# The new tokens' value projection as half units among the cross attention's units

## What was changed

The value projection leaves its place ahead of the cross attention. Its weights become eight half units (blocks) of 128 output columns, computed transposed (weights stationary, 512 tokens moving), and each is put into one stretch of seven units: one in batch 0's keys, two in batch 1's keys and batch 0's values together, and one in each of the keys of batches 2 to 6. A block is copied from PSUM, turned by four transposes and kept in SBUF, so the values' DRAM round trip goes. The last value unit now has the 65 cached rows alone. The new tokens' normalised softmax weights are turned separately into zero-padded pairs of batches. For batches 0 to 5 the turned attended rows are kept in the query's place, and six half tiles later add the new values to them, by a matmul with the identity and one with the weights; batches 6 and 7 add them in the turn itself. The score block of the tail moves to another bank, and ScalarE's copy of the score's lower half goes into the score buffer itself. The diff is cut.

```diff
+def attention_units():
+
+
+    blocks = iter(range(C))
+
+    def stretch(what, b, extra):
+        for u in range(7):
+            yield what, b, u
+            if u == (4 if what == "keys" else 2) and extra:
+                yield "block", None, next(blocks)
+
+    units = list(stretch("keys", 0, True))
+    for s in range(B):
+        if s + 1 < B:
+            units += stretch("keys", s + 1, s < 6)
+        units += stretch("values", s, s == 0)
+    assert next(blocks, None) is None
+    return units
+
+
+ATTENTION = attention_units()
...
+U_WO = U_KEYS0 + len(ATTENTION)
+LATE = 6
+HALVES = {("keys", 7, 3): 0, ("keys", 7, 5): 1, ("values", 6, 0): 2, ("values", 6, 2): 3, ("values", 6, 4): 4,
+          ("values", 7, 1): 5}
...
-            for n in range(8):
-                g, t = n // TT, n % TT
-                pool.wait_ge(evacuated, O_V + n + 1)
-                pool.dma_start(new_v_d[t * P:(t + 1) * P, g * HALF:(g + 1) * HALF],
-                               kvs[:, n % 2, :]).then_inc(kv_stored[n % 2], 16)
...
+            def new_weights(s):
+
+                rows = rows_of_step(s)
+                act.wait_ge(new_p_ready, s + 1)
+                if s == 0:
+                    act.wait_ge(late_p_cleared, 1)
+                elif s >= LATE:
+                    act.wait_ge(late_ready, 2)
+                act.activation(late_p[rows, (s // 2) % 3, rows], ps[rows, NEW_P_BANK, 0:QL], ACT.Copy).then_inc(new_p_copied, 1)
+
+            def attended(s):
+                act.wait_ge(o_ready, s + 1)
+                act.wait_ge(rinv_ready, s + 1)
+                if s > 0:
+                    act.wait_ge(ot_ready, s)
+                else:
+                    for j in range(2):
+                        act.wait_ge(kv_stored[j], 16 * 4)
+                act.activation(O[:, :], ps[:, 6:8, :].rearrange("p a n -> p (a n)"),
+                               ACT.Copy, scale=rinv[:, s % 2:s % 2 + 1]).then_inc(o_norm, 1)
+
+            def turned_copy(s):
+
+                act.wait_ge(ot_ready, s + 1)
+                view = ps[:, 6, :].rearrange("p (c n) -> p c n", c=C)
+                if s < LATE:
+                    act.wait_ge(q_split, s + 1)
+                    act.activation(q[:, s, :, :], view, ACT.Copy).then_inc(early_copied, 1)
+                else:
+                    act.activation(act_hi[:, :, s * QL:(s + 1) * QL], view, ACT.Copy).then_inc(ot_hi_done, 1)
+
+            def late(h):
+                act.wait_ge(late_ready, h + 1)
+                act.activation(half_tile(act_hi, h), ps[:, LATE_BANK, :].rearrange("p (c n) -> p c n", c=4),
+                               ACT.Copy).then_inc(late_hi, 1)
+
+            def block_copy(f):
+                act.wait_ge(block_ready, f + 1)
+                if f > 0:
+                    act.wait_ge(block_turned, f)
+                act.activation(block_t[:, :], ps[:, BLOCK_BANK, :], ACT.Copy).then_inc(block_copied, 1)
+
+            def new_v_copy(f):
+                act.wait_ge(block_turned, f + 1)
+                act.activation(new_v[:, :, f * P:(f + 1) * P], ps[:, NEW_V_BANK, :].rearrange("p (t n) -> p t n", t=TT),
+                               ACT.Copy).then_inc(new_v_copied, 1)
...
+            def weights_lo(s):
+                for h, (a, e) in enumerate(((0, 8), (8, NCH - 1))):
+                    dve.wait_ge(pt_hi_done, 2 * s + h + 1)
+                    dve.tensor_tensor(pt[:, a:e, QL:P], ps[:, 4 + h, 0:(e - a) * QL].rearrange("p (k n) -> p k n", n=QL),
+                                      pt[:, a:e, 0:QL], ALU.subtract).then_inc(pt_split, 1)
+                rows = rows_of_step(s)
+                dve.reciprocal(rinv[:, s % 2:s % 2 + 1], ps[:, 5, SUM_AT:SUM_AT + 1]).then_inc(rinv_ready, 1)
+                dve.wait_ge(rinv_ready, s + 1)
+                dve.tensor_scalar(scaled_ident[rows, :], ident[rows, rows], rinv[rows, s % 2:s % 2 + 1], None,
+                                  ALU.mult).then_inc(scaled_ready, 1)
+
+            def turned_lo(s):
+                n = s - LATE
+                to = (slice(None), slice(None), slice(s * QL, (s + 1) * QL))
+                dve.wait_ge(ot_hi_done, n + 1)
+                dve.tensor_tensor(act_lo[to], ps[:, 6, :].rearrange("p (c n) -> p c n", c=C), act_hi[to],
+                                  ALU.subtract).then_inc(ot_split, 1)
+
+            def late(h):
+                dve.wait_ge(late_hi, h + 1)
+                dve.tensor_tensor(half_tile(act_lo, h), ps[:, LATE_BANK, :].rearrange("p (c n) -> p c n", c=4),
+                                  half_tile(act_hi, h), ALU.subtract).then_inc(late_split, 1)
...
-            projection(U_V, O_V)
...
+            def turn_new_weights(s):
+
+                rows = rows_of_step(s)
+                pe.wait_ge(scaled_ready, s + 1)
+                pe.wait_ge(pt_split, 2 * s + 2)
+                if s + 1 < B:
+                    pe.wait_ge(s_evac, 4 * (s + 1) + 4)
+                pe.matmul(ps[rows, NEW_P_BANK, 0:QL], S[rows, KV:KEYS], scaled_ident[rows, :],
+                          start=True, stop=True).then_inc(new_p_ready, 1)
+
+            def turn_o(s):
+
+                pe.wait_ge(o_norm, s + 1)
+                if s >= LATE:
+                    pe.wait_ge(new_v_copied, C)
+                    pe.wait_ge(new_p_copied, s + 1)
+                rows = rows_of_step(s)
+                for c in range(C):
+                    out = ps[:, 6, c * QL:(c + 1) * QL]
+                    ins = pe.matmul(out, O[:, c * P:(c + 1) * P], twice[:, 0:QL], start=True, stop=(s < LATE))
+                    if s >= LATE:
+                        ins = pe.matmul(out, new_v[:, s // 2, c * P:(c + 1) * P], late_p[:, (s // 2) % 3, rows],
+                                        start=False, stop=True)
+                ins.then_inc(ot_ready, 1)
+
+            def late(h):
+
+                t = h // 2
+                pe.wait_ge(new_v_copied, C)
+                pe.wait_ge(early_copied, 2 * t + 2)
+                pe.wait_ge(new_p_copied, 2 * t + 2)
+                pe.wait_ge(block_copied, C)
+                if h > 0:
+                    pe.wait_ge(late_split, h)
+                for c in range(4):
+                    cc = 4 * (h % 2) + c
+                    out = ps[:, LATE_BANK, c * P:(c + 1) * P]
+                    pe.matmul(out, ident, q[:, 2 * t:2 * t + 2, cc, :], start=True, stop=False)
+                    ins = pe.matmul(out, new_v[:, t, cc * P:(cc + 1) * P], late_p[:, t, :], start=False, stop=True)
+                ins.then_inc(late_ready, 1)
+
+            def value_block(f, k):
+
+                if f == 0:
+                    pe.wait_ge(evacuated, O_QK + 16)
+                else:
+                    pe.wait_ge(block_copied, f)
+                unit_ready(k)
+                for c in range(C):
+                    at = slice(c * P, (c + 1) * P)
+                    ins = three(ps[:, BLOCK_BANK, :], hi[:, k % RING, at], lo[:, k % RING, at],
+                                act_hi[:, c, :], act_lo[:, c, :], c == 0, c == C - 1)
+                ins.then_inc(block_ready, 1)
+
+            def turn_block(f, s):
+
+                pe.wait_ge(block_copied, f + 1)
+                if f > 0:
+                    pe.wait_ge(new_v_copied, f)
+                if s >= 0:
+                    pe.wait_ge(pt_split, 2 * s + 1)
+                for t in range(TT):
+                    ins = pe.transpose(ps[:, NEW_V_BANK, t * P:(t + 1) * P], block_t[:, t * P:(t + 1) * P], ident)
+                ins.then_inc(block_turned, 1)
...
+                for n, (what, b, u) in enumerate(ATTENTION):
+                    k = U_KEYS0 + n
+                    if what == "block":
+                        value_block(u, k)
+                    elif what == "keys":
+                        s = b - 1
+                        if u == 2 and s > 0:
+                            turn_o(s - 1)
+                        if u == 3 and s >= 0:
+                            if turned_blocks:
+                                pe.wait_ge(new_v_copied, turned_blocks)
+                            turn_weights(s)
+                        score_block(b, u, k)
+                        if u == 6 and s < 0:
+                            turn_block(turned_blocks, s)
+                            turned_blocks += 1
                     else:
-                        ins.then_inc(unit_used, 1)
-
-            for u in range(7):
-                score_block(0, u)
-            step(0)
-            for s in range(1, B - 1):
-                step(s)
-            step(7, nxt=False)
-
-            pe.wait_ge(ot_split, B - 2)
+                        s = b
+                        if u == 0 and s == B - 1:
+                            turn_o(s - 1)
+                            turn_weights(s)
+                        if u in (1, 6) and turned_blocks < blocks_before(n):
+                            turn_block(turned_blocks, s)
+                            turned_blocks += 1
+                        if u == 2:
```

(260 more changed lines are left out.)

215 lines of the change are left out of this document (65 added, 150 removed).

## The program it belongs to

```python
def cross(x, ctx, wq, wk, wv, wo):            # x (8, 64, 1024), ctx (8, 1601, 1024), all fp32
    q, k_new, v_new = x @ wq.T, x @ wk.T, x @ wv.T
    k = concatenate([ctx, k_new], axis=1)     # 1665 keys a batch
    v = concatenate([ctx, v_new], axis=1)
    attn = softmax(q @ k.transpose(0, 2, 1) / 32, axis=-1)
    return (attn @ v) @ wo.T

x = x + cross(layernorm(x), ctx, ...)
x = x + self_attention(layernorm(x), w_qkv, w_out)    # 16 heads, causal
x = x + experts(layernorm(x), Wg, Wu, Wd, Wr)         # 8 experts, routed
```

## Baseline

| | us |
|---|---|
| median of three runs | 1297.01 |
| profiled execution, span | 1295.38, 1293.6 |
| TensorE busy | 1215.7 (94%) |
| VectorE busy | 829.4 (64%) |
| ScalarE busy | 626.6 (48%) |
| VectorE `lo` split of one unit, mean | 2.288 |
| ScalarE `hi` split of one unit, mean | 1.912 |

### Its profile

How to read it: one execution, slowest core, us unless ns; L and a number is a source line. 1 busy time by engine, 2 the same in 40 slices (tenths; PEclk the granted TensorE clock), 3 DMA queues, 4 the chain that set the end, 5 groups by cost and what they waited for, 6 DMA issues and landing times.

```text
span 1293.6 us, 18932 instructions
## 1 busy us (share of the span) xinstructions
PE 1215.7 (94%) x7634; PEld 1049.4 (81%) x7634; DVE 829.4 (64%) x1021; ACT 626.6 (48%) x570; POOL 100.0 (8%) x82
## 2 busy tenths in 40 slices
PE   4999989989999999999999399999999999999996
PEld 3888767767777788888887398989899999989894
DVE  7332489999999846644556475655565565656464
ACT  4111278989889733113542254444444445454440
POOL 0011100000000000000000011112111111121201
PEclk7999989999989899999999699999999999999998
DMA  8245199999999763221234366666766767676632
GB/s 307 86 131 195 74 375 333 394 378 384 387 386 382 266 267 143 105 98 66 83 124 161 98 212 210 215 216 205 217 207 221 215 207 211 215 216 225 192 131 32
DMA packets 47573, 277.14 MB, mean 214 GB/s; under 512 B 6072, under 2 KB 6216, under 8 KB 18720
## 3 DMA queue, kind: packets, MB, share of 16 engines
q1 hardware_dynamic: 36832, 245.58, 51.9%
q0 software_dynamic: 10688, 30.81, 9.5%
HBM read 258.02 MB, written 18.35 MB: 214 GB/s over the span
## 4 chain that ended last, share of the span: by engine, by line
PE 73%; DVE 16%; DMA 4%; issue 4%; ACT 2%; POOL 0%; SPq 0%; ACTq 0%; DVEq 0%; POOLq 0%
PE ps L1311 21%; PE ps L1312 21%; PE ps L1313 21%; DVE lo L830 11%; PE ps L1407 3%; DMA out<-y,target 2%; PE ps L1478 1%; ACT hi L569 1%; PE ps L1700 1%; DVE scores L908 1%; DMA raw_more<-new_values 1%; PE ps L1426 1%; PE ps L1542 1%; PE ps L1526 1%; PE ps L1325 0%
## 5 line engine op out<-in xcount | busy, mean ns | idle before, releaser
L830 DVE TENSOR_TENSOR lo<-raw,hi 128x2048 fp32r<-128x2048 f32 x198 | 450.6, 2288 | 168.5 <-ACT hi L569 166.6
L569 ACT ACTIVATE hi<-raw 128x2048 fp32r<-128x2048 f32 x198 | 376.7, 1912 | 288.9 <-PE ps L1313 269.4
L1311 PE MATMUL ps<-act_hi,hi 128*128 128x240 f32 (+1 forms) x1152 | 332.4, 289 | 8.2 <-DVE act_lo L853 4.8
L1313 PE MATMUL ps<-act_hi,lo 128*128 128x240 f32 (+1 forms) x1152 | 333.4, 289 | 0.0
L1312 PE MATMUL ps<-act_hi,hi 128*128 128x240 f32 x1024 | 282.5, 276 | 0.0
L1311 PEld LDWEIGHTS ps<-act_hi,hi 128*128 128x128 f32 x1152 | 218.2, 189 | 16.0 <-DVE act_lo L853 5.2
L1313 PEld LDWEIGHTS ps<-act_hi,lo 128*128 128x128 f32 x1152 | 218.8, 190 | 5.2
L1312 PEld LDWEIGHTS ps<-act_hi,hi 128*128 128x128 f32 x1024 | 193.1, 189 | 0.3
L1311 PE MATMUL ps<-hi,act_hi 128*128 128x512 f32 x384 | 151.2, 394 | 0.0
L1313 PE MATMUL ps<-hi,act_lo 128*128 128x512 f32 x384 | 149.6, 390 | 0.0
L1312 PE MATMUL ps<-lo,act_hi 128*128 128x512 f32 x384 | 149.5, 389 | 0.0
(11 more groups left out here) (212 smaller groups left out, 1383.0 us busy)
## 6 DMA issues: line engine op xcount, KB each, us to landing
raw<-weights SPq DMA_DIRECT2D x128, 1024.0 KB, 4.9
raw<-keys SPq DMA_DIRECT2D x32, 1024.0 KB, 7.6
raw<-context SPq DMA_DIRECT2D x32, 1024.0 KB, 8.8
raw_more<-keys SPq DMA_DIRECT2D x16, 1024.0 KB, 7.9
raw_more<-context SPq DMA_DIRECT2D x16, 1024.0 KB, 8.3
xq<-x_in SPq DMA_DIRECT2D x4, 512.0 KB, 5.1
new_keys_t<-kvs POOLq DMA_DIRECT2D x8, 256.0 KB, 3.4
new_values<-kvs POOLq DMA_DIRECT2D x8, 256.0 KB, 2.3
```

What stands on the lines that cost most here:

```text
L569: act.activation(part(hi, k, kind), part(raw, k, kind), ACT.Copy).then_inc(hi_done, 1)
L830: dve.tensor_tensor(part(lo, k, kind), part(raw, k, kind), part(hi, k, kind), ALU.subtract).then_inc(lo_done, 1)
L1311: pe.matmul(out, a_hi, b_hi, start=first, stop=False)
L1313: return pe.matmul(out, a_lo, b_hi, start=False, stop=last)
```

## On the chip

New time over old: 0.9953, so close to no change.

The kernel takes 1293.59 us (median of 20 runs, 1289.23 to 1302.18) where the kernel before takes 1298.62 (20 runs): a ratio of 0.9953, with a 95% interval of 0.9935 to 0.9972. That is 5 us less; 27 were forecast.

What follows compares the result with a forecast made beforehand. TensorE bounds the projection, VectorE the cross attention; moved, the two become almost even. Saving 43.5 us, less 19 given back, plus some 2 for the round trip: about 27 less, 1270 us, 1256 to 1287 with 8 chances in 10.

Steps and rivals of the forecast that it cites:

- 3 and 5 in the first two stretches: Cross attention: overlap estimated to give back 3 us in batch 0's keys (one block, little slack), 5 in the two-block step.
- The gain ahead: Ahead of the cross attention: removing the new tokens' value projection, 192 matmuls at TensorE's pace, saves 43.5 us.
- some 2 for the values' round trip through DRAM: Some 2 us more saved because the new values no longer make their round trip.
- 1 in each of five others: Five other cross-attention batches: 1 us given back in each, with TensorE about 33.5 us and VectorE near 34.5, almost even.
- the forecast summed up 28: TensorE's work per cross-attention batch before the change: key matmuls, value matmuls and turns, about 28 us, leaving 7 free.
- the narrow matmuls: Keys of a cross-attention batch: 16 narrow matmuls take about 0.9 us, beside 48 wide ones at 10.9 us.
- 8 were allowed: Start of cross attention: 3 us given back in batch 0's keys and 5 in the step with two blocks.
- 6 were allowed: End of cross attention: 2.5 us for the step with five half tiles, 3.5 for the last batch's half tile and turn.
- the forecast's figure for a matmul of the join: Half tiles late in cross attention: 8 matmuls of 128 rows each, near 0.2 us apiece, 1.7 us a half.

## Afterwards

### Why the prediction was wrong

- **The main cause, shown.** The moved projection is eight blocks of 24 matmuls among the cross attention's units. The forecast gave back 13 us for them (3 and 5 in the first two stretches, 1 in each of five batches) and took the rest of TensorE's 43.5 us as hidden behind VectorE; more than half of it stays on the path. With 21 of every 24 block matmuls left out, and all else of the change kept, the kernel took 1271.01 us against the change's 1293.59 (ratios to the kernel before of 0.9784 and 0.9953): 22.6 us for 8 x 21 x 0.227 = 38.1 us of matmuls, so only 15.5 of these 38.1 us were hidden. From the intervals of the two ratios I estimate 6 us either way; in the traces the last batch's copy started 21 us earlier (424.15 where it was 445.11). The rest of what the change puts into a batch is nearly free: without those matmuls a batch takes 35.8 us against 35.6 in the kernel before.
- **The gain ahead was nearly right.** The forecast was 43.5 us for the projection and some 2 for the values' round trip through DRAM; the cross attention began 42.9 us earlier. The 2 us were not measured by themselves.
- **The step that failed: "1 in each of five others".** For the five batches with one block, TensorE was put at about 33.5 us and VectorE near 34.5, and each such batch was to grow by 1 us. They grew by 14.5 / 5 = 2.9 us, to 38.4: 9.5 of the some 20 us by which the sum missed (26.5 us forecast, 6.7 found at the last batch's copy). Counting every interval between matmul starts of more than the usual 0.234 us as waiting, TensorE has 34.7 us of work and about 3.7 of waiting in such a batch. The work was 1.2 us undersized; counted alike, the kernel before already has 30.0 us a batch (two batches, 251.0 to 321.4 us) where the forecast summed up 28. One term was the narrow matmuls: one of 130 columns takes not a quarter of a wide one's time but nearly half. 8 wide and 16 such took 3.60 us (chain row below), so (3.60 - 8 x 0.234) / 16 = 0.108 us each. Most of the miss is the waiting.

The chain of the changed kernel, the last two key units of batch 1, 8 wide and 16 narrow matmuls:

```profile
159.19 3.60 PE ps L1501 x24
```

- **Why the waiting is there, read from the traces.** A whole batch was used as the unit of balance, as if the spare time of an engine anywhere in it could be spent anywhere. ScalarE and VectorE split units into four slots, and a slot comes free only when TensorE has used it. While TensorE works 5.45 us at a block, ScalarE stands 3.5 us for a free slot; afterwards it is busy for 15.62 of the 15.70 us of the values, and the chain that ended last runs over ScalarE there until one VectorE split releases the next batch's first keys. 33.2 us of ScalarE's work, 3.5 for the block and 1.1 for scores make 37.8 of the 38.4 us. VectorE's own sum is as near (34.8 us of work and 16.3 / 5 = 3.3 of waiting for ScalarE), so that ScalarE sets the pace in the values rests on the order of the waits; no run changed ScalarE's work alone, or the number of slots.
- **What doesn't explain it.** It isn't that the block stands in the keys: with the same blocks moved from the keys to the values the keys fell from 22.6 to 17.2 us, the values rose from 15.7 to 21.2, and a batch took 38.7 us. Finer grain in the order tried didn't help: with each block in two parts a batch took 38.1 to 39.7 us, ScalarE then waiting for other things. With six half splits a batch less on ScalarE and VectorE it took 36.8 us, and TensorE's waiting fell from 3.7 to 2.1 us, so the split work beside TensorE's explains nearly half of it; what the rest is remains open.
- **The first and last batches.** To the first copy of attended rows 10.3 us were lost where 8 were allowed. The last two batches lost 11.4 where 6 were allowed. They hold the join, the matmuls that add the new values to the attended rows. With most of these left out 5.5 us of it went away, at a lower granted clock (0.78 of full against 0.86), so the join accounts for about half, or for more if the slower clock took some of the gain back. The matmuls that turn batch 6's attended rows, which the forecast did not name, began behind a 2.1 us wait of TensorE and took 6.5 us (417.8 to 424.3) for 16, 0.4 us each, where the forecast's figure for a matmul of the join was near 0.2; most of that stretch was at 1.2 GHz (mean granted clock 0.56 of full).

On interleaving, the Trainium skill (Perfetto Trace Analysis, "Optimization Strategy") says that stretches with different limiting engines may gain by being interleaved. The runs agree in sign, a gain of 5 us, and show how far it went here: some 15.5 of 38.1 us were hidden.

The Trainium skill (TensorE: Matmul & The Clock Gate, "Architectural detail: the array is 16× 32×32, not 1× 128×128") says that ScalarE and VectorE are strictly first in, first out. The trace fits this without testing it: ScalarE ran nothing in its wait of 3.55 us for a block, and VectorE's wait of 3.00 us ended with the upper half that followed.

### What to carry to other kernels

Work moved under another engine's stage is not hidden by that engine's share of busy time alone. In this kernel the moved work brought three engines to within 2 us of each other (34.7, 34.8 and 33.2 us of work a batch), and the batch took 38.4: what was missing from the forecast was the waits between them. Look in the trace for which engine stands still while the moved work runs, and whether it has spare time later to make that up: here ScalarE had none. Price the moved work by leaving it out in place before looking for a better place for it.

### What the runs showed that was not expected

A batch came out at 38.4 to 39 us in three different orders of the same work, though in each ScalarE stood still at other points: 4.7 us a batch with the whole block in the keys, and 5.3 with the block in two parts. A matmul of 130 columns took 0.108 us and one of 512 took 0.234. The same experts took 488 us in one trace and 493 in the other, as much as the whole gain.
